# Holding back the second graph's codes, the rows and the late weights until the second graph's transposed x has landed, in a four-layer graph network on eight cores

## The chip, the cores and the metric

The kernel runs on the 8 cores of one Trainium2 chip. Each core works on 2 of the 16 graphs and never talks to another core. The time of a run is that of its slowest core, in microseconds.

## What is computed

Sixteen graphs of 512 nodes with 128 features each go through four graph layers; each layer is added to its input and normalised over the features. The four layers, cut to what matters:

```
x = LN(x + L0(x, adj))   # 8-head attention, masked by adj | adj^T | eye, then a 128-512-128 MLP, two layer norms
x = LN(x + L1(x, adj))   # graph attention: softmax over adj > 0 of leaky_relu(el_i + er_j), times x W
x = LN(x + L2(x, adj))   # relational: sum over r = 1..4 of (adj == r) @ x @ weight_r, plus bias
x = LN(x + L3(x, adj))   # two convolutions with root weight, (adj == 1) over degree, ELU
```

`adj` holds integers (here 0 and 1, about two ones per row); x and the weights are float32.

## The kernel before

Everything stays on chip; each core loads its inputs once and stores its output once. The adjacency matrix comes as "codes": a graph's matrix and its transpose side by side, cast from integers to bf16 by the DMA on its way in (GpSimd's queue, 256 KB per row tile as written). x comes twice: as rows, `x_b2` (256 KB a graph, for the residual), and transposed, `x_turned` (256 KB), the operand of the q, k and v projections. There is one `x_turned` buffer for both graphs, so the second graph's x can be loaded only when the first graph's value projection has read the first.

The work is cut into small pieces, and for each engine one fixed list gives their order (`PE_PROGRAM`, `ACT_PROGRAM`, `DVE_PROGRAM`, `POOL_PROGRAM`, `SP_PROGRAM`). A piece is named role.what.n@graph: `attn.S.7@0` is the eighth pair of score matmuls of the first graph. Engines run their lists in order and meet by semaphores only, so a piece that waits holds up everything behind it on its engine. The second graph's projections are woven into the first graph's attention. The stretch that matters here, as the lists have it:

- TensorE: ..., `next.proj.2@0` (value projection, L559), `attn.S.4@0` to `attn.S.6@0`, `next.proj.0@1` (L582: waits for `xT_loaded` = 32), `attn.S.7@0`, `next.proj.1@1` (L586), `attn.S.8@0`, `attn.M.0@0`, ...
- VectorE: ..., score reductions (L1130) up to `attn.S.12@0`, `next.proj.0@1` (L1114), `attn.S.13@0`, ...; later `next.barred.0@1` (L1092), the first reader of the second graph's codes.
- GpSimd: after its set-up, `next.adj.0@1` (L1351, the load of the second graph's codes), then `attn.mask.0@0` (L1404).
- SP: at its head the q, k, v weights and the column vectors; then `next.xT.0@1` (L534), `prep.weights.0@0` (L536 the rows, L538 the other weights), `attn.x.0@0`, `attn.x.0@1` (L530), and at the end the four stores.

The late weights are first read by TensorE's fold (L573), the rows by VectorE's fold and GpSimd (L1411, L1413). The first graph's transposed x is loaded from ScalarE's queue at the very start. `xT_loaded` counts 16 for each of the two loads of `x_turned`, so 32 means that the second has landed.

Of the kernel before, what the change touches and what calls it, by code (L numbers as in the profile page):

```python
# [15 lines left out]
GRAPHS = ALL_GRAPHS // CORES  # L16
# [160 lines left out]
def build(nc, x, xT, adj, weights, vec_rows, vec_cols, out):  # L177
    with ExitStack() as ctx:
# [3 lines left out]
        def sem(name):  # L182
            return ctx.enter_context(nc.semaphore(name))
# [117 lines left out]
        def ts(h):  # L301
            return slice(h * PER_HALF, (h + 1) * PER_HALF)

        def ns(h):
            return slice(h * PER_HALF * P, (h + 1) * PER_HALF * P)
# [20 lines left out]
        xT_loaded = sem("xT_loaded")  # L326
# [29 lines left out]
        scored = sem("scored")  # L356
# [158 lines left out]
        def steps(eng, pieces, piece):  # L515
            for role, what, n, g in pieces:
                piece(role, g, g % 2, what, n)
# [3 lines left out]
        @block.sync  # L521
        def _(sp):

            early = W_COLS["v"][1]
            sp.dma_start(wts[:, 0:early], weights[:, 0:early]).then_inc(qkv_in, 16)
            sp.dma_start(cols[:, :], vec_cols).then_inc(cols_in, 16)

            def piece(role, g, p, what, n):
                if what == "x":
                    sp.dma_start(x_b2[g][:, :, :].rearrange("p t c -> p (t c)"), x[g]).then_inc(x_loaded[g], 16)  # L530
                if what == "xT":

                    sp.wait_ge(v_proj, g)
                    sp.dma_start(x_turned[:, :], xT[g]).then_inc(xT_loaded, 16)  # L534
                if what == "weights":
                    sp.dma_start(rows[:, :, :].rearrange("p a b -> p (a b)"),  # L536
                                 vec_rows.partition_broadcast(P)).then_inc(rows_in, 16)
                    sp.dma_start(wts[:, early:], weights[:, early:]).then_inc(weights_in, 16)  # L538
                if what == "store":
                    sp.wait_ge(normed["late"][n], g * 2 + 2)  # L540
                    sp.dma_start(out[g][:, ns(n)], state[g][:, ts(n), :].rearrange("p t c -> p (t c)")).then_inc(stored, 16)

            steps(sp, SP_PROGRAM, piece)
            sp.wait_ge(stored, 16 * GRAPHS * HALVES)
# [801 lines left out]
        def _(pool):  # L1346
            def load_codes(g, n):

                if g:
                    pool.wait_ge(scored, 8)  # L1350
                    nc.gpsimd.dma_start(both_codes[g][:, :, :, :].rearrange("p t w n -> p (t w n)"),  # L1351
                                        adj[g]).then_inc(codes_in[g][0], 16)
                else:
                    nc.gpsimd.dma_start(both_codes[g][:, n, :, :].rearrange("p w n -> p (w n)"),
                                        adj[g][:, n * 2 * NODES:(n + 1) * 2 * NODES]).then_inc(codes_in[g][n], 16)

            load_codes(0, 0)
            nc.gpsimd.memset(minus_one[:, :], -1.0).then_inc(pool_consts, 1)
            nc.gpsimd.memset(eps_tile[:, :], EPS).then_inc(pool_consts, 1)
# [6 lines left out]
            for n in range(1, TILES):  # L1366
                load_codes(0, n)
# [29 lines left out]
            def piece(role, g, p, what, n):  # L1397
                if what == "adj":
                    load_codes(g, n)
# [94 lines left out]
```

## Time and profile before

| | us |
|---|---|
| three runs | 194.37, 195.45, 213.6 (median 195.45) |
| profiled execution | 194.94 |
| its span on the slowest core, core 7 | 193.1 |
| outside the span | 1.84 |
| spans of the eight cores | 187.7 to 193.1 |

The span goes from a core's first instruction to its last. Instruction times count from the span's start. The wait of an engine is the idle time ahead of an instruction, put down to what released it.

### The profile page before, as it was taken

The numbers are of one execution on the slowest core, as the hardware profiler recorded it, in microseconds if no ns is written. First come the engines' busy times: TensorE is split into PE (matmuls) and PEld (weight loads), VectorE is DVE, ScalarE is ACT, GpSimd is POOL, SyncE is SP. The second block draws the span as 40 slices with busy tenths as digits, with TensorE's granted clock in tenths as the row PEclk, the third lists the DMA queues.
The fourth block names the chain that finished last, engine by engine and source line by source line (L and its number), as shares of the span: only waits on it lengthen the run. The fifth ranks groups of instructions, "written<-read, shape, count | busy, mean of one in ns | idle before, by whom it ended". The sixth has DMA issues, their size and how long they took to land.

```text
span 193.1 us, 3133 instructions; the slowest of 8 cores (187.7 to 193.1 us)
## 1 busy us (share of the span) xinstructions
PE 165.7 (86%) x1012; PEld 101.3 (52%) x1012; DVE 142.6 (74%) x461; ACT 114.2 (59%) x269; POOL 65.4 (34%) x80
## 2 busy tenths in 40 slices
PE   7878409799999999999989998899869999997750
PEld 2225102454634436468243495587648996566550
DVE  4369904886989788894959959957897697675765
ACT  2281002787557557774879975478776973625732
POOL 5695000276267987375359000650000002000000
PEclk9996555999999999999999999999975999999996
DMA  6880999200000000000000000000000000010001
GB/s 124 68 138 0 153 233 300 79 0 0 0 3 2 3 0 0 3 0 0 0 3 2 0 2 3 0 0 0 3 2 0 0 3 0 0 54 2 3 0 54
DMA packets 2464, 5.99 MB, mean 31 GB/s; under 512 B 400, under 2 KB 912, under 8 KB 2192
## 3 DMA queue, kind: packets, MB, share of 16 engines
q0 software_dynamic: 720, 2.10, 8.1%
q1 hardware_dynamic: 1584, 3.43, 5.8%
q10 hardware_dynamic: 144, 0.26, 0.4%
q8 instruction: 8, 0.13, 0.3%
q14 instruction: 8, 0.07, 0.2%
HBM read 7.36 MB, written 0.52 MB: 41 GB/s over the span
## 4 chain that ended last, share of the span: by engine, by line
PE 61%; DVE 16%; DMA 11%; issue 5%; ACT 5%; DVEq 0%; POOLq 0%; ACTq 0%
PE C_bank L685 7%; DMA x_turned<-xT 5%; PE A_pair L736 4%; DMA codes<-adj 3%; DVE state L1157 3%; DMA wts<-weights 3%; PE ring L802 3%; PE ring L637 3%; PE ring L660 3%; PE B_bank L660 2%; DVE stats L1141 2%; PE B_bank L559 2%; PE A_pair L727 2%; PE C_bank L810 2%; PE B_bank L810 2%
## 5 line engine op out<-in xcount | busy, mean ns | idle before, releaser
L1404 POOL TENSOR_TENSOR probs<-probs,allowed 128x512 f32<-128x512 f32 x32 | 37.1, 1189 | 35.6 <-ACT probs L929 35.6
L1130 DVE CUSTOM_DVE_ANT_0 ring<-ring,barred 128x512 f32<-128x512 f32 x44 | 29.8, 715 | 2.3 <-PE B_bank L637 0.9
L929 ACT ACTIVATE probs<-ring 128x512 f32<-128x512 f32 x36 | 20.4, 603 | 9.6 <-PE ring L670 5.0
L929 ACT ACTIVATE probs<-B_bank 128x512 f32<-128x512 f32 x28 | 16.0, 596 | 3.0 <-PE B_bank L670 2.3
L1130 DVE CUSTOM_DVE_ANT_0 B_bank<-B_bank,barred 128x512 f32<-128x512 f32 x20 | 13.8, 708 | 4.7 <-PE B_bank L637 2.6
L637 PE MATMUL ring<-k_pack,q_pack 64*128 64x512 f32 x44 | 15.2, 502 | 2.2 <-DVE maxima L1130 1.4
L685 PE MATMUL C_bank<-probs,values 128*32 128x512 f32 x128 | 16.2, 601 | 0.0
L1157 DVE TENSOR_SCALAR state<-state,moments,rstd 128x128 f32<-128x128 f32 x40 | 13.6, 385 | 2.5 <-ACT rstd L1030 2.1
L1429 POOL TENSOR_TENSOR skip<-state,rows 128x512 f32<-128x512 f32 x2 | 3.0, 1492 | 33.8 <-DVE state L1157 33.8
L1027 ACT ACTIVATE log_var<-moments,eps_tile 128x2 f32<-128x2 f32 x24 | 7.1, 294 | 11.1 <-DVE moments L1146 11.0
L660 PE MATMUL ring<-q_pack,k_pack 64*128 64x512 f32 x36 | 12.2, 454 | 0.5 <-ACT probs L929 0.2
L637 PEld LDWEIGHTS ring<-k_pack,q_pack 64*128 64x128 f32 x44 | 6.2, 196 | 10.7 <-issue 4.9
L1141 DVE BATCH_NORM_STATS2 stats<-state 128x6 f32<-128x128 f32 x48 | 11.3, 281 | 0.4
L1422 POOL TENSOR_TENSOR skip<-state,rows 128x256 f32<-128x256 f32 x4 | 4.0, 1008 | 21.5 <-DVE state L1157 21.5
L906 ACT ACTIVATE q_hi<-A_pair,cols 128x512 fp32r<-128x512 f32 x2 | 1.4, 688 | 16.3 <-PE A_pair L582 16.3
L660 PE MATMUL B_bank<-q_pack,k_pack 64*128 64x512 f32 x28 | 10.9, 459 | 0.0
L664 PE MATMUL ring<-shift,hot 64*128 64x512 f32 x36 | 10.6, 391 | 0.0
L582 PE MATMUL A_pair<-x_turned,wts 128*128 128x512 f32 x4 | 3.2, 886 | 7.3 <-DMA x_turned<-xT 7.3
L664 PE MATMUL B_bank<-shift,hot 64*128 64x512 f32 x28 | 9.4, 403 | 0.0
L1130 DVE DVE_READ_ACCUMULATOR2_ANT maxima<- 128x1 f32 x64 | 8.9, 140 | 0.0
L637 PE MATMUL B_bank<-k_pack,q_pack 64*128 64x512 f32 x20 | 8.3, 522 | 0.4 <-ACT probs L929 0.4
L1114 DVE SCALAR_TENSOR_TENSOR q_lo<-A_pair,cols,q_hi 128x512 fp32r<-128x512 f32 x2 | 1.5, 751 | 9.2 <-ACT q_hi L906 9.2
(287 smaller groups left out, 445.1 us busy)
## 6 DMA issues: line engine op xcount, KB each, us to landing
wts<-weights SPq DMA_DIRECT2D x1, 1216.0 KB, 13.4
codes<-adj POOLq DMA_DIRECT2D x4, 256.0 KB, 6.6
codes<-adj POOLq DMA_DIRECT2D x1, 1024.0 KB, 10.6
rows<-vec_rows SPq DMA_DIRECT2D x1, 576.0 KB, 10.9
x_b<-x SPq DMA_DIRECT2D x2, 256.0 KB, 13.6
out<-state SPq DMA_DIRECT2D x4, 128.0 KB, 1.7
wts<-weights SPq DMA_DIRECT2D x1, 272.0 KB, 5.3
x_turned<-xT ACTq DMA_DIRECT2D x1, 256.0 KB, 5.5
```

The costliest lines, as they stand in the source:

```text
L637: nc.tensor.matmul(bank_of(g, "S", i), pair_of(q_packs, g, h)[:, t * P:(t + 1) * P], pair_of(k_packs, g, h), start=True, stop=True, tile_p ...
L660: nc.tensor.matmul(bank, pair_of(k_packs, g, h)[:, kt * P:(kt + 1) * P], pair_of(q_packs, g, h), start=True, stop=False, tile_position=pla ...
L664: last = nc.tensor.matmul(bank, hot[at, half, :], shift[g][grp][at, :], start=False, stop=on_pool, tile_position=place_of(h))
L685: last = nc.tensor.matmul(C_bank[j * SLOT:(j + 1) * SLOT, :], values[g][:, kt, grp * GROUP + j, :], probs[n % 4][:, j, :], start=(kt == 0) ...
L736: last = nc.tensor.matmul(A[h][:, i * P:(i + 1) * P], big_a[g][:, f, t * P:(t + 1) * P], w("ff2", f * P, (f + 1) * P), start=(f == 0 and i ...
L810: last = nc.tensor.matmul(nat(Y)[:, t, :], agg_T[g][n][:, t * P:(t + 1) * P], w("rel", (RELATION[n] - 1) * P, RELATION[n] * P), start=(n = ...
L929: nc.scalar.activation(probs[slot % 4][:, j, :], bank_of(g, "T", n), ACT.Exp, scale=SCALE).then_inc(exped, 1)
L1027: nc.scalar.activation(third(log_var[g][:, ts(h)]), moments[g][:, ts(h), 1:2], ACT.Ln, bias=eps_tile[:, :]).then_inc(log_ready[role], 1)
L1130: nc.vector.tensor_tensor_reduce(out=bank, in0=bank, in1=barred[g][:, t, :], scale=1.0, scalar=-3e38, op0=ALU.add, op1=ALU.max, accum_out= ...
L1141: last = nc.vector.bn_stats(stats[g][:, t, :], state[g][:, t, :])
L1157: last = nc.vector.tensor_scalar(rows_t, rows_t, moments[g][:, t, 0:1], rstd[g][:, t:t + 1], ALU.subtract, ALU.mult)
L1404: nc.gpsimd.tensor_tensor(probs[n % 4][:, j, :], probs[n % 4][:, j, :], allowed[:, n % TILES, :], ALU.mult).then_inc(masked, 1)
```

## The change

Two waits. SP waits for the second graph's transposed x ahead of the rows and the late weights (both x and the stores stand behind them on the same queue), and GpSimd, ahead of the load of the second graph's codes, waits for the same landing where it waited for the eighth score of the first graph.

```
                 if what == "weights":
+                    sp.wait_ge(xT_loaded, 16 * GRAPHS)
                     sp.dma_start(rows[:, :, :].rearrange("p a b -> p (a b)"),
                                  vec_rows.partition_broadcast(P)).then_inc(rows_in, 16)
                     sp.dma_start(wts[:, early:], weights[:, early:]).then_inc(weights_in, 16)
...
             def load_codes(g, n):
                 if g:
-                    pool.wait_ge(scored, 8)
+                    pool.wait_ge(xT_loaded, 16 * GRAPHS)
                     nc.gpsimd.dma_start(both_codes[g][:, :, :, :].rearrange("p t w n -> p (t w n)"),
                                         adj[g]).then_inc(codes_in[g][0], 16)
```

## Rows read from the trace of the kernel before

**Rows 1.** The page: span, and busy tenths in 40 slices of 4.83 us.
```profile
span 193.1 us, 3133 instructions; the slowest of 8 cores (187.7 to 193.1 us)
...
PE   7878409799999999999989998899869999997750
...
DMA  6880999200000000000000000000000000010001
```

**Rows 2.** Chain of waits of core 7: start, duration (us), what.
```profile
19.00 9.64 DMA x_turned<-xT
```

**Rows 3.** Timeline of core 7, 17 to 38 us: start, duration, instruction, [idle before].
```profile
17.27 0.58 POOL L1351 DMA_DIRECT2D codes<-adj  x1 [0.69 <-PE ring L637]
...
19.00 0.33 SPq L534 DMA_DIRECT2D x_turned<-xT  x1
...
20.95 0.79 PE L637 MATMUL B_bank<-k_pack,q_pack 64*128 64x512 f32 x1
...
23.62 0.13 DVE L1130 DVE_READ_ACCUMULATOR2_ANT maxima<- 128x1 f32 x1
...
28.68 2.08 PE L582 MATMUL A_pair<-x_turned,wts 128*128 128x512 f32 x2 [6.94 <-DMA x_turned<-xT]
...
32.24 0.69 DVE L1130 CUSTOM_DVE_ANT_0 B_bank<-B_bank,barred 128x512 f32<-128x512 f32 x1
...
37.60 4.52 POOL L1404 TENSOR_TENSOR probs<-probs,allowed 128x512 f32<-128x512 f32 x4 [19.76 <-ACT probs L929]
```

**Rows 4.** DMA issues of core 7: count, KB each, us from issue to landing.
```profile
wts<-weights SPq DMA_DIRECT2D x1, 1216.0 KB, 13.4
...
codes<-adj POOLq DMA_DIRECT2D x1, 1024.0 KB, 10.6
rows<-vec_rows SPq DMA_DIRECT2D x1, 576.0 KB, 10.9
...
out<-state SPq DMA_DIRECT2D x4, 128.0 KB, 1.7
...
x_turned<-xT ACTq DMA_DIRECT2D x1, 256.0 KB, 5.5
```

**Rows 5.** Windows of core 7: length, busy us (instructions), granted clock, DMA share, GB/s.
```profile
16.00:19.00 3.00, 2.85 (x12) 2.17 (x11) 3.00 (x12) 0.00 (x0) 1.16 (x3) 0.53 0.00 0
19.00:21.70 2.70, 2.55 (x6) 1.20 (x6) 2.70 (x11) 0.60 (x1) 0.00 (x0) 0.50 0.78 140
21.70:28.70 7.00, 0.06 (x2) 0.02 (x1) 2.05 (x7) 0.00 (x0) 0.00 (x0) 0.50 0.96 198
28.70:34.50 5.80, 5.31 (x10) 1.61 (x11) 2.93 (x8) 1.38 (x2) 0.00 (x0) 0.61 0.98 312
```
The busy columns are PE, PEld, DVE, ACT, POOL.

**Rows 6.** Spans and mean granted clock of cores 0, 3 and 6.
```profile
core 0: 188.9 us, clock 0.936
...
core 3: 191.1 us, clock 0.954
...
core 6: 187.7 us, clock 0.948
```

**Rows 7.** Chains of waits of cores 0, 3 and 6, in this order.
```profile
17.20 7.28 DMA x_turned<-xT
...
18.77 9.79 DMA x_turned<-xT
...
17.62 7.40 DMA x_turned<-xT
```

**Rows 8.** Timeline of core 7: first graph's projection, first readers of the delayed loads.
```profile
6.39 1.10 PE L582 MATMUL A_pair<-x_turned,wts 128*128 128x512 f32 x2 [0.33 <-DMA x_turned<-xT]
...
49.70 1.22 DVE L1092 TENSOR_TENSOR barred<-codes 128x2048 bf16<-128x2048 bf16 x1
...
52.20 0.49 PE L573 MATMUL A_pair<-wts,big_a 128*128 128x128 f32 x2
...
60.78 1.28 POOL L1413 TENSOR_TENSOR skip<-x_b,rows 128x512 f32<-128x512 f32 x1
```

More of the change, by code:

```diff
@@ L535, in piece @@
                 if what == "weights":
+                    sp.wait_ge(xT_loaded, 16 * GRAPHS)
                     sp.dma_start(rows[:, :, :].rearrange("p a b -> p (a b)"),
@@ L1349, in load_codes @@
                 if g:
-                    pool.wait_ge(scored, 8)
+                    pool.wait_ge(xT_loaded, 16 * GRAPHS)
                     nc.gpsimd.dma_start(both_codes[g][:, :, :, :].rearrange("p t w n -> p (t w n)"),
```

## The prediction

> **What bounds the kernel now.** Start with the page's 40 slices of 4.83 us [rows 1]. TensorE is at nine tenths or more in nearly all of them from 39 to 174 us, so it bounds the long middle, but between 19.3 and 29.0 us it has a hole (4 tenths, then 0), and there and in the slice after it the DMA engines are full. The chain of waits names the hole: the end of the program goes back to the load of the second graph's transposed x, 9.64 us from its issue at 19.00 to its landing at 28.64 [rows 2]. The timeline [rows 3] shows who stands behind it on the slowest core, core 7. TensorE ends its last score matmul at 21.74 (20.95 + 0.79) and then waits for x_turned until 28.68, 6.94 us, because next.proj.0@1 stands ahead of attn.S.7@0 in its fixed order. VectorE works on to 23.75 (23.62 + 0.13) on scores that were ready; its next piece is next.proj.0@1 too, and its next score reduction starts at 32.24, although that score's matmul was done before 21.74. So behind the landing stands a fixed 3.6 us (32.24 - 28.64: the projection's two passes, 2.08 us, then ScalarE's copy and VectorE's remainder) until VectorE goes on.
>
> What holds the load up is its company. The codes of the second graph (1024 KB) are issued on GpSimd's queue at 17.27, 1.73 us ahead of it; the rows, the late weights and both x follow on its own queue [rows 3, 4]. The codes land at about 27.9 (17.27 + 10.6), x 0.8 us after them. From 21.7 to 28.7 the DMA engines are 0.96 busy [rows 5]: the 256 KB that everybody waits for are served among more than 3 MB that nobody needs yet.
>
> Is this wait really on the path to the end? The eight cores answer that by themselves: I set the span of a core [rows 6] beside the landing of this load on it, which is issue plus duration [rows 7]. Core 0: landed 24.48, ended 188.9, so 164.4 us after the landing. Core 6: 25.02 and 187.7, so 162.7. Core 3: 28.56 and 191.1, so 162.5. Core 7: 28.64 and 193.1, so 164.5 [rows 1, 2]. The smallest and the largest of the eight are among these four. Where the load lands some 4 us earlier, the core ends some 4 us earlier; what follows the landing takes 162.5 to 164.5 us whatever came before. A microsecond of earlier landing is a microsecond of time, as long as TensorE is waiting when it lands.
>
> **The change, part by part.** Two waits, no other instruction more or less.
>
> 1. *The load of x alone.* Its issue at 19.00 does not move: SP waits there for the first graph's value projection, which the change doesn't touch. Beside it nothing of this core is in flight any more: from 16 to 19 us the DMA engines stood at 0.00 [rows 5], so the first graph's codes are in. Its duration alone is not in the trace. From below: a 128 KB store lands after 1.7 us, and twice the bytes can't be quicker. From above: the first graph's x, the same 256 KB, took 5.5 us on this core at the program's start, beside 272 KB of weights and the first codes, with all eight cores starting at once [rows 4]. The store with 128 KB more at the 198 to 312 GB/s of the flood [rows 5] makes 2.1 to 2.4 us. I take 2.8: nearer to the store, since the load will be about as alone as that is, with 0.4 us for the other cores, which ask for theirs at the same time. Landing at 21.8 instead of 28.64: 6.84 us. More than 6.9 can't come from this term, because TensorE gets to the projection at 21.74 only.
>
> The Trainium skill ("DMA: Bandwidth & Descriptors", section "Anatomy of one DMA — SWDGE (gpsimd) path") fits one DMA as about 2.0 us plus its bytes at 436 GB/s; an estimate from that page is 2.6 us for 256 KB, landing at 21.6, and the gain would be the whole 6.9. For 128 KB the page's fit gives 2.3 us where [rows 4] have 1.7, so the trace is on the shorter side of it.
>
> 2. *SP's wait.* Queued behind it on SP are the rows, the late weights, both x and the stores. All but the stores move from right behind x's issue to about 21.9. First reader of the late weights is the fold on TensorE at 52.20, in the new time 52.20 - 6.84 = 45.4. The rows and x are read later (GpSimd at 60.78, new 53.9) [rows 8].
>
> 3. *GpSimd's wait.* It stood for the eighth score and issued at 17.27; now it issues at about 21.9. Behind it GpSimd has only the first mask, before which it idles 19.76 us, to 37.60 (new 30.8) [rows 3]. That costs nothing. First reader of these codes is VectorE at 49.70 [rows 8], new 42.9.
>
> 4. *Do the delayed loads arrive in time?* The longest row for a delayed load on this core's page is 13.4 us, for the weights [rows 4]; with SP's issues in sequence that is some 35 to 37 us. Pessimistic: all loads share one start and the codes end last. The flood of before kept the DMA engines at 0.78 from 19.0 to 21.7, then at 0.96 to 0.98 up to 34.5, about 14.5 us of work with x in it [rows 5]; started at 22 to 23 it is over by 38. That leaves 5 us before VectorE wants the codes and 7 before TensorE wants the weights. Nothing is late next; behind the landing the same order of work follows as before. This cover gone, each microsecond of lateness costs one.
>
> 5. *The clock.* TensorE ran at 0.53 to 0.50 granted, the lower of its two levels, from 16 us through the hole, and at 0.61 in the mean of 28.7 to 34.5, where the upper one came back [rows 5]. I expect the same after the earlier landing, since from 16 to 19 us TensorE was busy 2.85 of 3.00 us and still low. From below: if the clock rises early with the hole gone, the projection takes 1.10 as the first graph's did [rows 8] and not 2.08, for q and for k, up to 2.0 us more gain. From above: should it stay low longer, the eight after-landing times, which hold early and late rises alike, bound the price at their spread of 2 us, and core 7 is at its upper end already.
>
> Sum: 193.1 - 6.84 = 186.3 us of span on core 7, plus the 1.84 outside it (194.94 - 193.1) = 188.1. Does another core end later? Core 0, with 164.4 behind a landing at 20.0 (17.20 + 2.8), comes to 184.4, core 3 to 21.6 + 162.5 = 184.1. Core 7 stays the slowest. The profiled run is 0.5 below the median of the three runs shown, one of which (213.6) is far out; the forecast is made against the profiled run.
>
> **The rivals.** (a) *x is only partly freed.* Another core's flood may meet the load: the cores issue it from 17.20 to 19.00 [rows 3, 7], and one that is done early begins its own flood near 20 us. For it: cores 0 and 6 landed in 7.3 to 7.4 us and cores 3 and 7 in 9.6 to 9.8, so company beyond a core's own may matter. Against it: an early core's flood is asked for only as the late core's 2.8 us run out. At 5.5 us it gives 190.8; at core 0's 7.28 it gives 192.6, within 2%. (b) *The clock comes back sooner*: 188.1 - 2.0 = 186.1. (c) *A new wait takes the old one's place, and it is slower.* VectorE's piece at 49.70 is in order; if the second graph's codes are late there, all of that graph's scores are late. It costs nothing up to a landing at 42.9, eats the gain from there to 49.7, and beyond that makes the kernel slower: the codes would have to take over 27.8 us from an issue at 21.9, 2.6 times their 10.6. At 30 us it would be 51.9 - 49.7 = 2.2 slower, 197.1. The Trainium skill speaks for this rival ("DMA: Bandwidth & Descriptors", section "Rules for kernel authors"): to overlap, issue a DMA early and wait on it late. Its page "SBUF — State Buffer" (section "SBUF: two separate sides") adds that VectorE's two-port modes lock GpSimd out while it writes its DMA's descriptors. Here GpSimd's issue took 0.58 us while VectorE was busy 3.00 of 3.00 us [rows 3, 5], so no row shows that lock-out. (d) *The wait is not the one that counts*: this hole closes and another opens, 194.9; the eight cores speak against it.
>
> **How the numbers follow.** Forecast 188.1 with 0.63; (b) 0.12; (a) 0.20, of which 0.13 stays over 2% faster; (c) 0.03; (d) 0.02. Two per cent, about what a measurement of this kernel tells from no change, is 3.9 us, passed by any landing up to 5.7 us after the issue. Faster 0.63 + 0.12 + 0.13 = 0.88, same 0.07 + 0.02 = 0.09, slower 0.03. The range goes from (b), 186.1, to the load's upper bound, 190.9; what lies above is the slower part of (a), (c) and (d), about 0.12.
>
> **What would show it.** In the changed trace x should land 2 to 3.5 us after its issue, TensorE's wait at L582 fall from 6.94 to under 1 us, the DMA engines fill only from about 22 us on, and VectorE at L1092 and TensorE at L573 wait for no DMA. The time from TensorE's start on the projection to the end should be 162.5 to 164.5 us again. A landing over 5.5 us, a wait of L1092 for the codes, or an after-landing time off by more than 1 us would prove a step wrong.

## The result, and the profile after

The changed kernel takes 188.28 us (187.67 to 189.23); the kernel before, measured beside it, 194.35 to 195.45. The ratio is 0.967, 95% interval 0.961 to 0.974: faster, by 6.4 us in the mean. The forecast was made against the profiled execution, and between the profiled executions it is 6.69 us (194.94 and 188.25) where 6.84 had been forecast (188.1). Executions in a slower state, in which the cores of one die show a lower granted clock and a longer time, are left out of all ratios, medians and ranges here; the 213.6 us of the kernel before is counted among them. The slowest core of the profiled execution is now core 5, not core 7; L-numbers from line 536 on are one higher than before.

The page of the slowest core after, the same slices as in [rows 1], now of 4.66 us and counted from 0:

```profile
span 186.5 us, 3133 instructions; the slowest of 8 cores (182.2 to 186.5 us)
...
PE   7877988999999999999899989899589999979750
...
DMA  5990289920000000000000000000000000010001
```

The hole in TensorE's row is gone (slices 4 and 5 were 4 and 0, they are 9 and 8), and the DMA engines, idle in slice 3 and at 2 tenths in slice 4, where x is loaded, fill from slice 5 on. The load itself, in the chains of waits of cores 1, 5 and 7 after, against 9.64 in [rows 2]:

```profile
18.80 3.60 DMA x_turned<-xT
...
19.13 2.76 DMA x_turned<-xT
...
19.44 3.66 DMA x_turned<-xT
```

On the other five cores it took 2.5 to 3.0 us. Then the timeline of core 5 after, line for line against [rows 3] and [rows 8]:

```profile
19.13 0.33 SPq L534 DMA_DIRECT2D x_turned<-xT  x1
...
21.05 0.79 PE L638 MATMUL B_bank<-k_pack,q_pack 64*128 64x512 f32 x1
...
21.91 0.33 SPq L537 DMA_DIRECT2D rows<-vec_rows  x1
21.94 2.08 PE L583 MATMUL A_pair<-x_turned,wts 128*128 128x512 f32 x2
22.18 0.58 POOL L1352 DMA_DIRECT2D codes<-adj  x1 [6.14 <-DMA x_turned<-xT]
...
25.50 0.69 DVE L1131 CUSTOM_DVE_ANT_0 B_bank<-B_bank,barred 128x512 f32<-128x512 f32 x1
...
30.86 4.51 POOL L1405 TENSOR_TENSOR probs<-probs,allowed 128x512 f32<-128x512 f32 x4 [8.10 <-ACT probs L930]
...
42.97 1.22 DVE L1093 TENSOR_TENSOR barred<-codes 128x2048 bf16<-128x2048 bf16 x1
...
45.48 0.49 PE L574 MATMUL A_pair<-wts,big_a 128*128 128x128 f32 x2
...
54.07 1.28 POOL L1414 TENSOR_TENSOR skip<-x_b,rows 128x512 f32<-128x512 f32 x1
```

TensorE goes from its last score (21.84) to the projection with 0.10 us between. VectorE's next score follows 3.6 us behind the landing, as before. GpSimd waits 6.14 us for the landing, ahead of a first mask for which it then still idles 8.10. The first readers of the delayed loads come within 0.2 us of the forecast (42.9, 45.4, 53.9), and no row of them names a DMA. The rest of the program is what it was: from TensorE's start on the projection to the end the eight cores take 161.4 to 164.6 us, 162.5 to 164.5 before.

The delayed loads on core 5 after (KB, us from issue to landing; before, core 7 had 13.4, 10.6 and 10.9):

```profile
wts<-weights SPq DMA_DIRECT2D x1, 1216.0 KB, 15.8
...
codes<-adj POOLq DMA_DIRECT2D x1, 1024.0 KB, 16.7
rows<-vec_rows SPq DMA_DIRECT2D x1, 576.0 KB, 6.3
```

All share one start now, and the codes are in at 38.9 (22.18 + 16.7), 4.1 us ahead of VectorE's piece. The least room is core 2's, 2.8 us (in at 38.85, wanted at 41.60).

Why does core 5 end last, although x lands later on cores 1 and 7? Windows of cores 5 and 7 after, in this order, late in the program (columns as in [rows 5]):

```profile
131.00:145.00 14.00, 11.26 (x65) 8.95 (x64) 11.21 (x46) 10.07 (x29) 0.00 (x0) 0.76 0.00 1
...
131.00:145.00 14.00, 11.07 (x83) 8.93 (x82) 12.73 (x54) 12.08 (x34) 0.00 (x0) 1.00 0.00 1
```

Core 5 stands at the lower clock for 6.8 us of this stretch (0.50 from 135.7 to 142.5 us), core 7 does not. The cores that have such a 6.8 us, 3 and 5 after and 0 and 7 before, take 164.2 to 164.6 us behind the start of the projection; those that do not take 161.4 to 163.2, and core 1 before, with half as long a stretch, 163.9. So most of the 2 us by which the cores differ behind the landing goes with this late stretch. That the lower clock there is its cause is not tested.

### The profile page after: what moved, and what is told of

Its sections match the earlier page's. It is cut to its first block, busy times and chain, and to the rows that moved or that the text cites. A ratio compares the mean times of both kernels' runs of the same rounds, so it can differ in the third digit from the quotient of the medians.

```text
span 186.5 us, 3133 instructions; the slowest of 8 cores (182.2 to 186.5 us)
## 1 busy us (share of the span) xinstructions
PE 165.7 (89%) x1012; PEld 101.3 (54%) x1012; DVE 142.3 (76%) x461; ACT 114.3 (61%) x269; POOL 65.1 (35%) x80
## 4 chain that ended last, share of the span: by engine, by line
PE 64%; DVE 16%; DMA 8%; issue 6%; ACT 5%; DVEq 0%; POOLq 0%; ACTq 0%
PE C_bank L686 7%; PE A_pair L737 4%; DMA codes<-adj 3%; DVE state L1158 3%; PE ring L661 3%; PE ring L803 3%; DMA wts<-weights 3%; PE ring L638 3%; DVE stats L1142 2%; PE B_bank L560 2%; PE B_bank L661 2%; PE A_pair L728 2%; PE C_bank L811 2%; PE B_bank L811 2%; PE ring L560 2%
## 5 line engine op out<-in xcount | busy, mean ns | idle before, releaser
L686 PE MATMUL C_bank<-probs,values 128*32 128x512 f32 x128 | 16.2, 601 | 0.0
L1158 DVE TENSOR_SCALAR state<-state,moments,rstd 128x128 f32<-128x128 f32 x40 | 13.6, 386 | 2.5 <-ACT rstd L1031 2.1
L1028 ACT ACTIVATE log_var<-moments,eps_tile 128x2 f32<-128x2 f32 x24 | 7.1, 295 | 11.0 <-DVE moments L1147 10.9
L665 PE MATMUL ring<-shift,hot 64*128 64x512 f32 x36 | 10.6, 391 | 0.0
L661 PEld LDWEIGHTS ring<-q_pack,k_pack 64*128 64x128 f32 x36 | 5.1, 184 | 5.6 <-DVE maxima L1131 1.9
L1147 DVE BATCH_NORM_AGGREGATE moments<-stats 128x2 f32<-128x6 f32 x48 | 5.8, 163 | 1.7
## 6 DMA issues: line engine op xcount, KB each, us to landing
codes<-adj POOLq DMA_DIRECT2D x1, 1024.0 KB, 16.7
x_b<-x SPq DMA_DIRECT2D x2, 256.0 KB, 16.7
```

Of the source, the lines that this page charges most:

```text
L661: nc.tensor.matmul(bank, pair_of(k_packs, g, h)[:, kt * P:(kt + 1) * P], pair_of(q_packs, g, h), start=True, stop=False, tile_position=pla ...
L665: last = nc.tensor.matmul(bank, hot[at, half, :], shift[g][grp][at, :], start=False, stop=on_pool, tile_position=place_of(h))
L686: last = nc.tensor.matmul(C_bank[j * SLOT:(j + 1) * SLOT, :], values[g][:, kt, grp * GROUP + j, :], probs[n % 4][:, j, :], start=(kt == 0) ...
L1158: last = nc.vector.tensor_scalar(rows_t, rows_t, moments[g][:, t, 0:1], rstd[g][:, t:t + 1], ALU.subtract, ALU.mult)
```

## The experiments

Each edit is against the changed kernel. Which of the two waits does it? First GpSimd's alone, then SP's alone.

```
-                    sp.wait_ge(xT_loaded, 16 * GRAPHS)
```

> Only GpSimd's wait is kept; the rows, the late weights and both x follow right behind the second graph's transposed x on SP's queue, as before the change. Theory of the prediction (any company delays the load, the codes most because they are 1.73 us ahead): x lands 3.5 to 5 us after its issue, TensorE waits 1.5 to 3 us on the slowest core, 189 to 190 us. Rival A (the codes alone held it up): landing within 3.7 us as with both waits, 188.3 us. Rival B (its own queue held it up): landing after 7 us or more, 192 us or more.

188.89 us (187.68 to 190.12), ratio to the kernel before 0.967 (0.961 to 0.972), the same as with both waits. On its slowest core, core 0, the rows are issued 0.37 us behind x, the weights 0.85, and x still lands 3.9 us after its issue (DMA issues and timeline of core 0):

```profile
x_turned<-xT SPq DMA_DIRECT2D x1, 256.0 KB, 3.9
```
```profile
18.31 0.33 SPq L534 DMA_DIRECT2D x_turned<-xT  x1
18.68 0.43 SPq L536 DMA_DIRECT2D rows<-vec_rows  x1
19.16 0.43 SPq L538 DMA_DIRECT2D wts<-weights  x1
...
22.28 1.17 PE L582 MATMUL A_pair<-x_turned,wts 128*128 128x512 f32 x2 [1.17 <-DMA x_turned<-xT]
22.52 0.58 POOL L1351 DMA_DIRECT2D codes<-adj  x1 [6.92 <-DMA x_turned<-xT]
```

By core the landing is 2.6 to 3.9 us, against 2.5 to 3.7 with both waits, and TensorE waits 1.17 us at most. That is rival A but for 0.1 to 0.2 us on three cores; the theory of the prediction had the wait (1.5 to 3 us on the slowest core) and the time (189 to 190 us) somewhat too long. What stands behind x on its own queue hardly holds it up.

```
-                    pool.wait_ge(xT_loaded, 16 * GRAPHS)
+                    pool.wait_ge(scored, 8)
```

> Only SP's wait is kept; the second graph's codes are issued after the eighth score as before, some 1.7 us ahead of x, and x has no other company. Theory of the prediction: x shares with the codes until these are in, which alone take some 7 us: landing 4.5 to 6 us after the issue, 190 to 191.5 us. Rival A (the codes alone held it up): landing 9 to 10 us after the issue on the late cores, 194 to 195 us. Rival B (its own queue held it up): landing within 3.7 us, 188.3 us.

194.48 us, ratio 0.996 (0.994 to 0.998): 0.75 us (0.4 to 1.2 by the interval), about a ninth of the gain. Core 7, its DMA issues and its timeline:

```profile
codes<-adj POOLq DMA_DIRECT2D x1, 1024.0 KB, 10.8
...
x_turned<-xT SPq DMA_DIRECT2D x1, 256.0 KB, 9.4
```
```profile
16.92 0.58 POOL L1352 DMA_DIRECT2D codes<-adj  x1 [0.69 <-PE ring L638]
...
18.65 0.33 SPq L534 DMA_DIRECT2D x_turned<-xT  x1
...
28.06 2.08 PE L583 MATMUL A_pair<-x_turned,wts 128*128 128x512 f32 x2 [6.67 <-DMA x_turned<-xT]
```

With nothing but the codes in flight on its core, x lands at 28.0, 0.3 us behind them, and TensorE waits 6.67 us of the former 6.94. Rival A holds: the codes alone did it, and the theory of the prediction (4.5 to 6 us) is wrong here.

The profile also counts what each queue moved. Core 7 of this run, first from x's issue at 18.65 to 23.50 us, then from there to x's landing at 28.04 (queue, packets, MB, share of the engines; q0 is GpSimd's queue, q1 SP's):

```profile
q0 software_dynamic: 67, 0.55, 87.5%
...
q0 software_dynamic: 77, 0.50, 53.7%
q1 hardware_dynamic: 144, 0.26, 16.1%
```

Of x not one packet moves in the first 4.85 us, while 67 of the codes' 144 do; all 144 of x go in the stretch of the other 77. In the changed kernel x's first packet follows its issue by 0.9 to 1.0 us on seven cores and by 1.8 on core 7.

Is it that the codes are ahead, or that they are there? Two edits put them between the extremes.

```
-                    pool.wait_ge(xT_loaded, 16 * GRAPHS)
+                    pool.wait_ge(v_proj, 1)
```

> SP's wait is kept; GpSimd waits for the first graph's value projection, the event on which SP issues x, so the second graph's codes are issued within half a microsecond of x instead of 1.7 us ahead of it or 2.8 us behind. Theory A (the engines serve what was queued first, the codes hurt because they are ahead): x lands within 4 us of its issue, 188 to 189.5 us. Theory B (flows in flight together share the engines, so x ends late whoever was first): landing 5 us or more after the issue, 190.5 us or more.

190.36 us (188.59 to 190.65), ratio 0.976 (0.970 to 0.982), between the times of the two theories. The codes were issued 0.27 us behind x. On cores 0, 2, 4 and 6, which issue at 16.2 to 16.7, x landed after 2.6 to 2.9 us, as if alone. On cores 1, 3, 5 and 7, which issue at 17.3 to 19.7, it took 3.8 to 4.6. This does not tell the theories apart, because the two loads hardly met: on no core had a packet of the codes moved before half of x's had. Core 7, from x's issue at 18.68 to 21.80 us, has no line of GpSimd's queue:

```profile
q1 hardware_dynamic: 82, 0.17, 19.2%
```

On the four later cores x's own first packet comes 2.0 to 2.4 us after its issue, on the early ones after 1.0. Their own codes, of which nothing had moved by then, cannot be the reason. That another core's codes were in flight is a likely one, but not shown: the times of each core count from its own start.

```
-                    pool.wait_ge(xT_loaded, 16 * GRAPHS)
-                    nc.gpsimd.dma_start(both_codes[g][:, :, :, :] ..., adj[g]).then_inc(codes_in[g][0], 16)
+                    pool.wait_ge(scored, 8)
+                    nc.gpsimd.dma_start(both_codes[g][:, 0:2, :, :] ..., adj[g][:, 0:4 * NODES]).then_inc(codes_in[g][0], 16)
+                    pool.wait_ge(xT_loaded, 16 * GRAPHS)
+                    nc.gpsimd.dma_start(both_codes[g][:, 2:4, :, :] ..., adj[g][:, 4 * NODES:8 * NODES]).then_inc(codes_in[g][1], 16)
```

(The second semaphore that goes with it is left out here.)

> SP's wait is kept; the second graph's codes are cut in two loads of 512 KB, the first issued after the eighth score as in the kernel before, the second when x has landed. Theory A (x waits for the codes that are ahead of it): the first half is in some 5 us after its issue, x right behind it, 3.5 to 5.5 us after its own issue, 189 to 191 us, between the kernels before and after. Theory B (sharing among flows): x takes about twice its lone time, 5 to 6 us, 190.5 to 191.5 us. A landing over 7 us would say that the bytes ahead don't count, only that such a load is there.

190.28 us (190.01 to 191.33), ratio 0.978 (0.973 to 0.984). x took 3.8 to 5.5 us; on core 7, where the half is issued 1.74 us ahead, 4.8 (timeline of core 7):

```profile
17.56 0.58 POOL L1352 DMA_DIRECT2D codes<-adj  x1 [1.35 <-PE ring L638]
19.30 0.33 SPq L534 DMA_DIRECT2D x_turned<-xT  x1
...
24.12 2.07 PE L583 MATMUL A_pair<-x_turned,wts 128*128 128x512 f32 x2 [2.12 <-DMA x_turned<-xT]
24.37 0.53 POOL L1355 DMA_DIRECT2D codes<-adj  x1 [6.23 <-DMA x_turned<-xT]
```

What moved there from x's issue at 19.30 to 22.30 us (a packet counts with its whole time, so the share can pass 100%):

```profile
q0 software_dynamic: 119, 0.49, 102.7%
```

Of the half's 144 packets 119 have moved before x's first. On core 3, where the half is issued only 0.23 us ahead of x, x's packets go first all the same, and x lands after 3.8 us.

So the delay goes with the codes that move ahead of x: on core 7 x takes 9.4 us behind 1024 KB and 4.8 behind 512 KB, and with none ahead 2.5 to 3.0 where no other core seems to be in the way. That fits theory A for the first half of the delay; the second half of the codes then moves together with x (77 and 144 packets in e2). Theory B, sharing from the start, came near the landing of this run but does not fit the first 4.85 us of e2. It is not a matter of GpSimd's queue alone: in the changed kernel the codes stand in the same way behind the rows, issued 0.27 us ahead of them on SP's queue. On core 5 the codes are issued at 22.18, and up to 27.30 us only SP's of the two queues moves anything, where in the kernel before the codes began 1.3 to 2.8 us after their issue:

```profile
q1 hardware_dynamic: 154, 0.73, 63.0%
```

From which point do late codes cost? They were moved back in GpSimd's list.

```
-    next.adj.0@1 attn.mask.0@0 attn.mask.2@0 ...
+    attn.mask.0@0 next.adj.0@1 attn.mask.2@0 ...
```

> Both waits are kept, and the second graph's codes move one piece back on GpSimd, behind the first mask, so their issue moves from 22 to about 35.5 us. By then the other loads are nearly in, so they should take 6 to 8 us and land at 42 to 43, just when VectorE comes to L1092. Theory (lateness costs nothing up to that point): 188.3 us, within 0.5. Rival C (VectorE's piece is already the late one after the change, or the codes are slowed by other traffic): 3 us or more slower, 191 or more.

190.8 us (190.53 to 190.96), ratio 0.976 (0.973 to 0.979), 2.5 us slower than the changed kernel (1.9 by the ratios). The codes took longer than expected even by themselves, 7.8 to 10.1 us, so they missed the point on seven of eight cores. Core 2, the slowest, issues them at 34.17 and waits 2.27 us (timeline of core 2):

```profile
44.27 1.23 DVE L1093 TENSOR_TENSOR barred<-codes 128x2048 bf16<-128x2048 bf16 x1 [2.27 <-DMA codes<-adj]
```

The expected size of the load was wrong; that a wait at this place costs about its length is borne out.

```
-    next.adj.0@1 attn.mask.0@0 attn.mask.2@0 ...
+    attn.mask.0@0 attn.mask.2@0 next.adj.0@1 ...
```

> As the run before with the codes another piece back, behind the second mask, so issued at about 43 and landing at 49 to 50 us, some 6 to 7 us after VectorE comes to L1092. Theory (from that point each microsecond of lateness costs one): 194 to 195.5 us, the whole gain eaten, with the wait in front of L1092 for the codes. Rival (slack in the order of the first graph's scores takes some of it): 190 to 192 us.

200.9 us (200.69 to 200.99), ratio 1.028 (1.025 to 1.031): slower than the kernel before, as rival (c) had it, and by more than one for one. Timeline of its slowest core, core 7, and then windows of it (columns as in [rows 5]):

```profile
52.64 1.23 DVE L1093 TENSOR_TENSOR barred<-codes 128x2048 bf16<-128x2048 bf16 x1 [9.66 <-DMA codes<-adj]
...
56.28 0.79 PE L638 MATMUL ring<-k_pack,q_pack 64*128 64x512 f32 x1 [9.11 <-DVE maxima L1131]
```
```profile
48.00:54.00 6.00, 0.00 (x0) 0.00 (x0) 1.33 (x2) 0.12 (x1) 2.04 (x2) 0.60 0.49 98
54.00:60.00 6.00, 3.72 (x15) 1.31 (x15) 3.93 (x13) 0.00 (x0) 0.00 (x0) 0.50 0.00 0
60.00:66.00 6.00, 6.00 (x31) 1.93 (x27) 3.83 (x12) 3.76 (x9) 2.54 (x3) 0.76 0.01 4
```

VectorE waits 9.66 us; TensorE, which runs out of free banks, is idle 9.11. Against the changed kernel this is 12.6 us (200.9 - 188.3; 11.9 by the ratios), 2 to 3 more than the wait. In the windows TensorE's granted clock goes to the lower level in the hole and stays there for the first 6.5 us behind it (56.3 to 62.8 us), where the score matmul takes 0.79 us for 0.39. The size fits the rest of the price; no run separates it.

What is left of the wait, and of the clock, behind the change?

```
+                    if g == 0 and 1 <= n <= 6:
+                        pe.wait_ge(pack_in, 6)
+                        keep_busy(probs[3][:, 0, :].bitcast(BF16), 1, C_bank[:, :])
```

> Both waits are kept; after each of the score pairs 1 to 6 of the first graph TensorE runs one 128x512 bf16 matmul on a constant into the idle accumulator bank (it adds to no result), to see what the clock alone is worth in the stretch from 14 to 30 us, in which it stands at the lower level on most cores. Theory (the projections at 1.1 instead of 2.1 us each are on the path): 186 to 187.5 us if the clock stays up. Rival (the added matmuls, some 0.4 us each, delay the scores, or the clock falls all the same): 188.3 us or more.

188.3 us (187.48 to 188.81), ratio 0.967 (0.962 to 0.971): no difference. On cores 0, 1, 4 and 5 the projection then ran at the upper level (1.05 to 1.13 us), on the other four it stayed at the lower (1.90 to 1.92), and those decide: the two that ended last, cores 3 and 7 (186.7 and 185.9 us), are among them. Behind the start of the projection these four take 164.0 to 164.2 us, the first four 161.4 to 162.7; but the same four also have the 6.8 us at the lower clock at 133 to 142 us, of the others only core 1 half of it. The price of the clock in the projection is thus not settled by this run.

```
-                    sp.wait_ge(v_proj, g)
-                    sp.dma_start(x_turned[:, :], xT[g]).then_inc(xT_loaded, 16)
+                    sp.wait_ge(xT_loaded, 16)
+                    sp.wait_ge(codes_in[0][TILES - 1], 16)
+                    sp.dma_start(x_turneds[g][:, :], xT[g]).then_inc(xT_loaded, 16)
```

(The lines that read the new buffers are left out here.)

> Both waits are kept; the second graph's transposed x gets a buffer of its own, so its load no longer waits for the first graph's value projection and is issued when the first graph's last codes have landed, about 16 us. It should land before TensorE comes to the projection on every core, and what waits behind it goes out some 2 us sooner. Theory (all that is left of the wait goes, 0 to 1.4 us by core in the changed kernel, and then the scores bound): 187 to 188 us. Rival (the core that ends last had no wait left): 188.3 us, no difference.

187.96 us (187.64 to 189.5), ratio 0.967 (0.962 to 0.972), not to be told from the changed kernel. TensorE waits for x on no core (it starts the projection at 19.7 to 22.0), but on the changed kernel only cores 1, 2 and 7 still waited, 0.34 to 0.99 us.

If, with x in, the first graph's scores set the pace, an earlier start of these should show. The last two kernels try that, and the changed kernel ran again beside them.

> The changed kernel as it is, beside the two that follow on the same chip: 188.3 us, 187.5 to 189.

188.05 us (187.33 to 189.01), ratio 0.966 (0.962 to 0.970).

```
-    next.bmax.0@0 next.blt.0@0 next.bmax.1@0 next.blt.1@0 next.bdiag.0@0 next.bdiag.1@0 attn.S.0@0 attn.S.1@0
+    next.bmax.0@0 next.blt.0@0 next.bdiag.0@0 attn.S.0@0 attn.S.1@0 next.bmax.1@0 next.blt.1@0 next.bdiag.1@0
```

> The changed kernel, with one move in VectorE's list: the three pieces that make the mask of the first graph's second row tile go behind the score reductions attn.S.0@0 and attn.S.1@0, which need the first row tile alone. On the cores that end last VectorE waits 2.2 to 2.3 us for the second tile's codes while these two scores stand ready. Theory (behind x the scores of the first graph set the pace from 14 us on, so 1.3 us of them done earlier are 1.3 us of time, as far as x lands in time): 187 to 187.6 us; with x issued earlier by as much, since its issue waits for the value projection. Rival (TensorE's arrival at the projection or the landing of x is unmoved): 188.3 us.

188.01 us (186.93 to 188.77), ratio 0.965 (0.962 to 0.968). The first score reduction moves from 12.3 to 14.7 us to 11.7 to 13.0, yet the time does not follow measurably: inconclusive.

> The same move on top of the own buffer for the second graph's x, so that x is in before TensorE comes to its projection wherever that is. Theory: 186.5 to 187.3 us, the fastest of all. Rival: as the kernel with the buffer alone, 188 us.

187.29 us (186.78 to 187.8), ratio 0.963 (0.960 to 0.965), against 0.966 (0.962 to 0.970) of the changed kernel beside it. Its median is the lowest of all, 0.8 us below the changed kernel's beside it, but the intervals overlap; that it beats the changed kernel is likely, not shown.

## Why the prediction was right

The path and the size of the gain were right; that the number came out within 0.2 us (188.25 for 188.1) is in part luck. The sum was made for core 7. There x was issued 0.44 us later (19.44), took 3.66 us for 2.8 and landed at 23.10 for 21.8, and the time behind the projection was 162.5 us for 164.4, without the late stretch at the lower clock. With the 164.4 of before, core 7 would have come to 189.4 (23.14 + 164.4 + 1.84). The two misses passed each other, and on another core, 5, the forecast's landing and its long time behind it happened to meet.

- *What bounds, and the eight cores as evidence:* right. On the core that ends last x lands at 21.89 instead of 28.64, 6.75 us sooner, the span is 6.6 us shorter, and the time from TensorE's projection to the end is again 161.4 to 164.6 us. The spread of 2 us in it does not follow from when the load lands, nor mainly, as step 5 had it, from when the clock rises behind the hole, but goes with the clock at 133 to 150 us.
- *The load alone, 2.8 us:* right on the core that ended last (2.76), 2.5 to 3.0 on six cores and 3.6 to 3.7 on two. The 2.6 us that the prediction worked out from the Trainium skill ("DMA: Bandwidth & Descriptors", section "Anatomy of one DMA — SWDGE (gpsimd) path") goes by a fit for loads issued by GpSimd, and x is issued by SP; it came near all the same.
- *Its company:* too wide. The step said x is "served among more than 3 MB that nobody needs yet" and held back everything; e1 and e2 show that the 1024 KB of codes issued ahead of it account for all but 0.75 us, and the 2.3 MB of rows, weights and x behind it on its queue for next to nothing. No run shows that SP's wait, one of the two edits, is needed beside the other. Why x's first packet had to wait until 67 of the codes' 144 had moved (e2) is open. The Trainium skill ("DMA: Bandwidth & Descriptors", section "Queues, rings and completion order") has each engine take turns among its queues, and change only when it has drained a whole packet, typically 9 to 17 descriptors. What the profile counts as 144 packets of the codes is 9 for each of 16 engines in the mean. If these are the descriptors of one such packet on each engine, x has to see the codes through by that rule too, but the trace does not show where a packet in this sense ends.
- *Do the delayed loads arrive in time:* yes, with less room than forecast. The step had 35 to 37 us, at worst 38 (the longest row of a delayed load was 13.6, for x, and not 13.4, without consequence); the codes were in at 38.9 on core 5 and 39.7 on core 7 (23.4 + 16.3), since all loads now share one start (16.7 for 10.6). 4.1 us were left on core 5 and 2.8 on core 2, for the step's 5. It had "each microsecond of lateness costs one"; at 2.3 us of wait (e4) that holds, at 9.7 (e5) it was 1.2 to 1.3 for one, and the clock fell with it.
- *The clock:* as taken, on the cores that end last: 0.50 up to 26 to 29 us on cores 1, 5 and 7. On core 2 it came back by 20 us; its projection took 1.12 and its time behind it was the shortest, 161.4 us, against 162.5 to 162.8 on the five cores that rose later and had no late stretch. So rival (b) is real for single cores, and worth some 1 us there, but the slowest core decides.
- *Core 7 stays the slowest:* wrong, and made good by core 5, as said above. Which core issues x late, and which has the late stretch at the lower clock, differs from run to run.
- *Rival (a):* present in part. Cores 1 and 7 took 3.6 to 3.7 us; by their own times they issued x (18.80 and 19.44) when cores 0 and 6 had just begun their flood or were about to (18.82 and 18.52), but the starts of the cores are not known against each other. The Trainium skill ("HBM Reference", section "Specifications (TRN2)") says that the two cores of a pair share the bandwidth of one memory; in each pair 0/1, 2/3, 4/5, 6/7 of the kernel before one core got x in 7.3 to 7.6 us, the other in 9.6 to 10.1. That agrees, but no run shows that it is the memory that holds the other up. It cost 0.9 to 1.0 us of wait on two cores and nothing on the one that ended last.

## What to carry to other kernels

When an engine waits for a small load, look at what is already in flight when it is issued, before anything that follows it: here a 1 MB load on another queue, issued 1.7 us ahead for a reader 32 us away, cost some 6 us, and what was issued behind it cost next to nothing. Hold such a load back until the urgent one has landed, and work out beforehand when its own first reader comes, with all delayed loads sharing one start: there were 2.8 us left on the tightest core. Past that point lateness cost about its length at 2.3 us, and more than that at 9.7, with TensorE idle for 9.1 us and its clock low behind it. On several cores that run the same program unevenly, the spread between cores in one trace is an experiment already made: landing against span by core gave the size of this gain before anything was run. But such a set of points also holds what differs between the cores later: here 2 us of it went with the clock 110 us behind the landing. And compare a forecast with the core that it was made for, too, and not only with the slowest one.

## What had not been expected of the hardware

A load issued on SP's queue 1.7 us behind a 1024 KB casting load on GpSimd's queue landed when that load did (9.4 us for 256 KB, 0.3 us behind it), after 4.8 us with half as much ahead, and after 2.6 to 2.9 when it was issued 0.27 us earlier than the codes on cores that were first. For the first 4.85 us after its issue it moved no packet at all, while the load ahead moved 67 of its 144. With 2.3 MB issued right behind it on its own queue it took 2.6 to 3.9. The other way round it is the same: codes issued on GpSimd's queue 0.27 us behind the rows on SP's moved nothing for 5.1 us.

TensorE's clock stood at the lower level for 6.8 us once more, 110 us after the landing, on some cores of a run and not on others, with the same instructions; the cores with this stretch took 164.2 to 164.6 us behind the start of the projection, those without it 161.4 to 163.2.
